# Half of the second layer's gate products move from VectorE to GpSimd, with a second pass on ScalarE

**Trace summary.** How to read it: one execution, slowest core, us unless ns; L and a number is a source line. 1 busy time by engine, 2 the same in 40 slices (tenths; PEclk the granted TensorE clock), 3 DMA queues, 4 the chain that set the end, 5 groups by cost and what they waited for, 6 DMA issues and landing times.

```text
span 2364.5 us, 48601 instructions
## 1 busy us (share of the span) xinstructions
PE 2033.5 (86%) x13758; PEld 1522.2 (64%) x13758; DVE 1946.7 (82%) x4846; ACT 1215.9 (51%) x1950; POOL 668.3 (28%) x1019
## 2 busy tenths in 40 slices
PE   6117999999999997787998988989989889899897
PEld 6104666666666664665777777767767777777776
DVE  5776888888888885346999998998999989999997
ACT  3003555655556555333554655555556555556564
POOL 3012454455544555004031121130311211202110
PEclk9999999999999999898999999999999999999999
DMA  6000111110111100560000000000000000000000
GB/s 242 0 0 25 29 29 30 29 29 27 29 29 30 29 27 19 145 162 10 1 14 8 6 10 7 6 15 2 12 9 5 11 7 6 15 2 12 8 1 10
DMA packets 74098, 64.18 MB, mean 27 GB/s; under 512 B 8208, under 2 KB 70544, under 8 KB 73648
## 3 DMA queue, kind: packets, MB, share of 16 engines
q1 hardware_dynamic: 69744, 53.35, 7.9%
q0 software_dynamic: 4160, 8.53, 1.1%
HBM read 24.49 MB, written 20.58 MB: 19 GB/s over the span
## 4 chain that ended last, share of the span: by engine, by line
PE 21%; DVE 21%; issue 9%; ACT 2%; DVEq 1%; POOL 0%; ACTq 0%; POOLq 0%
DVE s_acc L1570 5%; PE s_ps_d L1904 5%; DVE s_gh L1549 3%; DVE s_fmax L1585 3%; PE s_ps_c L134 3%; PE s_ps_c L136 2%; PE s_ps_c L1822 2%; PE s_ps_c L135 2%; DVE s_cur L1638 1%; PE s_ps_u L134 1%; DVE s_feat L1587 1%; PE s_ps_d L1913 1%; PE s_ps_u L136 1%; PE s_ps_u L135 1%; ACT s_feat L1708 1%
## 5 line engine op out<-in xcount | busy, mean ns | idle before, releaser
L767 DVE TENSOR_REDUCE a_mx<-a_ps_a 128x2 f32<-128x512 f32 x512 | 334.7, 684 | 74.3 <-PE a_ps_a L925 72.2
L1697 ACT ACTIVATE s_h<-s_ps_u,pack 128x512 f32<-128x512 f32 x256 | 176.0, 687 | 279.5 <-PE s_ps_u L136 279.5
L1904 PEld LDWEIGHTS s_ps_d<-s_down,s_h 128*128 128x128 f32 x2048 | 263.2, 191 | 83.4 <-DVE s_acc L1570 57.4
L1904 PE MATMUL s_ps_d<-s_down,s_h 128*128 128x128 f32 x2048 | 277.0, 278 | 38.9 <-DVE s_acc L1570 38.9
L861 ACT ACTIVATE a_ex<-a_ps_s 128x1024 f32<-128x1024 f32 x256 | 261.4, 1022 | 8.9 <-PE a_ps_s L946 8.5
L1702 ACT ACTIVATE s_th<-s_ps_g,s_half_b 128x512 f32<-128x512 f32 x256 | 174.7, 683 | 170.6 <-PE s_ps_g L136 170.1
L925 PE MATMUL a_ps_a<-a_kz,a_qs 128*128 128x512 f32 x512 | 222.5, 466 | 35.5 <-ACT a_full L855 16.7
L1570 DVE SCALAR_TENSOR_TENSOR s_acc<-s_ps_d,s_w,s_acc 128x128 f32<-128x128 f32 x768 | 215.0, 342 | 0.7 <-PE s_ps_d L1904 0.7
L946 PE MATMUL a_ps_s<-a_qm,a_kz 128*128 128x256 f32 x1024 | 209.4, 326 | 0.0
L1549 DVE SCALAR_TENSOR_TENSOR s_gh<-s_ps_g,s_gate_b,s_h 128x512 f32<-128x512 f32 x256 | 190.4, 744 | 11.9 <-issue 11.6
L646 POOL CAST a_upper<-a_full 128x256 fp32r<-128x256 f32 x256 | 114.9, 449 | 297.8 <-ACT a_full L855 213.6
(11 more groups left out here) (339 smaller groups left out, 4585.8 us busy)
## 6 DMA issues: line engine op xcount, KB each, us to landing
a_kz<-a_ks SPq DMA_DIRECT2D x256, 64.0 KB, 2.0
slots_in<-n_zero SPq DMA_DIRECT2D x8, 736.0 KB, 19.3
e_xs<-slots_in SPq DMA_DIRECT2D x23, 256.0 KB, 2.9
e_w<-pack_dram SPq DMA_DIRECT2D x46, 128.0 KB, 2.3
slots_out<-e_y SPq DMA_DIRECT2D x23, 256.0 KB, 2.5
x<-x_dram SPq DMA_DIRECT2D x8, 512.0 KB, 4.3
out_dram<-s_res SPq DMA_DIRECT2D x16, 256.0 KB, 2.3
pack<-pack_dram SPq DMA_DIRECT2D x1, 2656.0 KB, 13.8
```

The lines of the kernel that those rows point to most:

```text
L767: dve.tensor_reduce(mx[:, r.par, t, 4 * g + 2 * jp:4 * g + 2 * jp + 2], ps_a[place % 2][:, :].rearrange("p (h k) -> p h k", h=2), AX.X, AL ...
L1697: act.activation(h[:, x % 2], ps_u[:, :], ACT.Identity, bias=step(x)[1]).then_inc(h_ready, 1)
L1904: last = pe.matmul(ps_d[:, tiles(t)], h2[:, x % 2, tiles(t)], down[:, step(x)[4], :], start=(x == 0 and t == 0) or x >= NS, stop=x >= NS, ...
```

**Starting point.**

- median of 3 executions: 2367.09 us (2365.11 to 2368.47)
- profiled execution: 2366.44 us, span 2364.5 us, mean granted TensorE clock 0.987
- busy over the whole span: PE 2033.5, DVE 1946.7, ACT 1215.9, POOL 668.3 us
- busy from 1600 to 1800 us, in the second layer: PE 183.56, DVE 183.71, ACT 113.75, POOL 36.98 us

**Reference program.**

```python
for j in range(2):
    h = einsum('nh,ehi->eni', xf, exp_Wup) + exp_bup
    h = silu(einsum('eni,eij->enj', h, exp_Wg) + exp_bg) * h
    eo = einsum('eni,eih->enh', h, exp_Wdown) + exp_bdown
    combined = einsum('ne,enh->nh', weights, eo)
    s = silu((xf @ share_Wup + share_bup).reshape(-1, 2, I) @ share_Wg + share_bg) * s
    y = xf + combined + (s @ share_Wdown + share_bdown).sum(axis=1)
    xf = y * rsqrt(mean(y * y) + EPS) * norm_w[j]
```

**Modification.** For odd steps, ScalarE makes tanh as before and adds one to it in a second pass in place; GpSimd multiplies that by the gate product, where VectorE had done both in one operation. In slot k of GpSimd's list the product of step k - 1 stands behind the gathers and the row addition of that slot and ahead of the rest of it: the split of the next input, the two roots and the residual addition. Even steps stay as they were. The semaphore that tells of the finished product becomes two, one for even and one for odd steps.

```diff
+            def silu(r, x):                      # GpSimd
+                pool.wait_ge(gh_ready, 8 * r.b + x + 1 + BASE)
+                pool.wait_ge(th_ready, 8 * r.b + x + 1 + BASE)
+                pool.wait_ge(down_made, 8 * r.b + x - 1 + BASE)
+                pool.tensor_tensor(h2[:, 1], th[:, 1], gh[:, 1], ALU.mult).then_inc(h2_ready[1], 1)
...
                 if nxt and nxt.cyc == 0 and k == 0:
                     add_rows(nxt)
+                r, x = behind(k, 1, prev, run)
+                if r and x % 2:
+                    silu(r, x)
                 if k == 5 and nxt:
                     halve(nxt)
...
                 dve.scalar_tensor_tensor(gh[:, x % 2], ps_g[x % 2][:, :], gate_b[:, x:x + 1], h[:, x % 2],
                                          ALU.add, ALU.mult).then_inc(gh_ready, 1)
+                if x % 2:
+                    return
...
                 dve.scalar_tensor_tensor(h2[:, x % 2], th[:, x % 2], 1.0, gh[:, x % 2],
-                                         ALU.add, ALU.mult).then_inc(h2_ready, 1)
+                                         ALU.add, ALU.mult).then_inc(h2_ready[0], 1)
...
             def tanh(r, x):
                 act.wait_ge(gate_made, 8 * r.b + x + 1 + BASE)
-                act.wait_ge(h2_ready, 8 * r.b + x - 1 + BASE)
+                act.wait_ge(h2_ready[x % 2], 4 * r.b + x // 2 + BASE)
                 act.activation(th[:, x % 2], ps_g[x % 2][:, :], ACT.Tanh, bias=half_b[:, x:x + 1],
-                               scale=0.5).then_inc(th_ready, 1)
+                               scale=0.5).then_inc(th_own if x % 2 else th_ready, 1)
+                if x % 2:
+                    act.wait_ge(th_own, 4 * r.b + x // 2 + 1 + BASE)
+                    act.activation(th[:, 1], th[:, 1], ACT.Copy, bias=1.0).then_inc(th_ready, 1)
...
             def down_step(r, x):
-                pe.wait_ge(h2_ready, 8 * r.b + x + 1 + BASE)
+                pe.wait_ge(h2_ready[x % 2], 4 * r.b + x // 2 + 1 + BASE)
```

More of the change, by code:

```diff
@@ L1295, in second_block @@
         up_made, h_ready, gate_made, th_ready = sem("s_up_made"), sem("s_h_ready"), sem("s_gate_made"), sem("s_th_ready")
-        h2_ready, down_made, acc_step = sem("s_h2_ready"), sem("s_down_made"), sem("s_acc_step")
-        gh_ready = sem("s_gh_ready")
+        down_made, acc_step = sem("s_down_made"), sem("s_acc_step")
+        gh_ready, th_own = sem("s_gh_ready"), sem("s_th_own")
+        h2_ready = [sem("s_h2_even"), sem("s_h2_odd")]
         route, tanh_in, tanh_out, w_ready = sem("s_route"), sem("s_tanh_in"), sem("s_tanh_out"), sem("s_w_ready")
```

**Estimate beforehand.** The prediction took TensorE and VectorE as equally full in the second layer (183.56 and 183.71 of 200 us), each waiting in turn for the other. It summed 2367 - 7 - 12 = 2348 us, range 2322 to 2369.

**Effect.** Run time went up by 1.3%.

The changed kernel takes 2396.84 us, the median of four executions (2390.68 to 2405.29), against 2367.77 us for the kernel before in the same comparison. The ratio is 1.0127, with an interval from 1.0095 to 1.016: it is slower by 29 us, where 2348 us was forecast.

What follows compares the result with a forecast made beforehand.

Steps and rivals of the forecast that it cites:

- The norm gets faster: Norm, second layer: GpSimd's residual addition would come after it; about 1.2 us less in each of 15 runs, 12 us taken.
- Little of the 85 us taken from VectorE lies on the path: Second layer: 120 of 240 (tanh + 1) products at 710 ns leave VectorE, some 85 us; only 7 us counted as gain.
- The reason: Odd products are made in even slots, where VectorE then waits for TensorE's feature product: 0.74 us idle after step 1's.
- ScalarE's second pass falls in gaps: Second layer: ScalarE's extra pass for the moved products runs in gaps where it waits for TensorE.
- GpSimd's order as the way to a slower kernel: Step 5's product stands behind two gathers and a split; TensorE waiting 1 us in half of 32 runs gives 2383 us.
- the sum: Whole kernel: 2367 us less 7 us for the products and 12 us at the norm gives 2348 us.

**Why the prediction was wrong.**

The main cause: GpSimd's multiplications and additions hold up the small VectorE operations of the router, and the change put more of them beside it. The router is the chain of fifteen operations, 128x24 elements and 0.18 us each, that picks the experts for a run; VectorE makes it in the last slot of the run before. GpSimd's product of step 5 stood behind two gathers, so that it ran into the router, and it pushed GpSimd's row addition into it as well. Three operations of 0.18 us became 1.63, 1.03 and 1.31 us, each ending within 0.05 us of a GpSimd operation. Of the four kinds of run (two sides, two cycles) the router of the first (side 0, cycle 0) went from 4.03 to 6.53 us, and that of the last (side 1, cycle 1) from 3.68 to 4.85 us. TensorE, which needs the gate product that VectorE makes right behind the router, stood idle up to 2.9 us at a stretch, and its granted clock fell to 0.50 behind the gap: 51 us of the second layer's loop at half clock, 7 us before. The measured loss of 29 us is in these two kinds of run (24 us and 4 us by their lengths). With GpSimd's order alone changed, so that product and row addition lie ahead of and behind the router, the same work on the same engines took 2347.6 us, ratio 0.9909 to the kernel before.

Point by point, against what the prediction said:

- *The norm gets faster because GpSimd's residual addition no longer runs beside it; 12 us.* Right in mechanism and size. Its operations went from 577 to 338 ns, and TensorE's wait for it from 19.5 to 6.0 us, 13.5 us in all.
- *Little of the 85 us taken from VectorE lies on the path; 7 us.* The reason was right, and even 7 us was too much. In the middle two kinds of run, which GpSimd's row addition does not disturb, the same four products are gone, and the runs are 0.11 and 0.14 us longer; their routers are 0.22 and 0.14 us longer, so that the products gave back some 0.1 us a run at most. The freed time has turned into waiting: VectorE's wait for TensorE's feature products rose from 41.5 to 104.6 us.
- *ScalarE's second pass falls in gaps.* Right: without it the kernel took 2399.5 us, as against 2396.8 us with it.
- *GpSimd's order as the way to a slower kernel: the product of step 5 behind two gathers and a split, TensorE waiting 1 us for it in half the runs, 2383 us.* The place was right and the victim wrong. TensorE waited 2.4 us in all for GpSimd's products. What the late product did was to meet the router. The sum for it was off as well: it puts 16 us on the 2367 us of before and leaves out the 19 us of gains; with them it would be 2364 us, no slower kernel.
- The step that failed is the sum: it took the effect of GpSimd's work on VectorE only as a gain, at the place that GpSimd leaves, and put it at nothing at the places to which that work would go. There it measured 2.50 us more router in each of seven runs and 1.17 us in each of seven others, 26 us, and 44 us more at half clock. The trace of before held the warning, in the slot of the router:

```profile
1718.75 1.27 POOL L1419 TENSOR_TENSOR x<-x,s_yr 128x512 f32 x1 [0.28 <-POOL s_yr L1415]
...
1719.04 1.03 DVE L1526 TENSOR_TENSOR s_gb<-s_g,pack 128x24 f32<-128x24 f32 x1
...
1723.88 0.50 PE L134 MATMUL s_ps_g<-s_x_hi,s_gate_hi 128*128 128x512 f32 x1 [0.98 <-DVE s_gh L1549]
```

A router operation of 0.18 us already took 1.03 us there, and TensorE waited 0.98 us behind that router. GpSimd work that moves later can land on it.

That the kernel with GpSimd's product at the head of its slot comes out at the forecast 2348 us is partly luck. The forecast's gain at the norm is in it (TensorE's wait for it is 6.2 us there), but its 7 us for the products are not; in their place the routers came out shorter than before, 3.22 against 4.03 us and 3.21 against 3.68 us, some 9 us over seven runs of each kind, which the forecast did not count.

How the loss divides between the longer router and the clock was not tested by a run of its own, but runs that differ only in the clock show a price. In the changed kernel, the last kind of run took 40.2 us without a stretch at half clock (three times) and 41.8 to 42.0 us with one of 3.4 us (four times), with routers of 4.8 to 5.0 us in both: 1.6 us a stretch. The router itself is paid in full: with the row addition alone put behind the product, the first kind's router takes 4.63 us against 3.22 us with the product at the head of its slot, and its runs without half clock 42.7 against 41.3 us. An estimate of the whole: the disturbed runs of the first kind last 45.86 us against 40.89 us with the product at the head of its slot, 4.97 us more. Their router is 3.31 us longer (6.53 against 3.22), so some 1.7 us are left for the 5.4 us at half clock, 12 us in seven runs; the last kind has two more stretches than before, 3 us. With 26 us of router, and 13.5 us given back at the norm, that makes 27 to 28 us, beside the 28 us by which these runs grew.

That the longer router alone is enough for the lower clock is shown: with the old kernel and only a longer router (5.73 and 4.65 us in the two kinds of run), 47.8 us of the loop were at half clock and the kernel took 2412.3 us. The size of one gap does not decide it: in the kernel before TensorE stood idle for 2.06 us ahead of 1753.5 us and the clock stayed at 1.00, while with the row addition alone put behind the product 3.4 us at half clock came in three places where the longest gap in the 8 us ahead was 0.9 us. What does decide it is not shown.

The Trainium skill has the rule, on the page "SBUF — State Buffer", section "Who interferes with whom": a VectorE instruction with two inputs in SBUF contends with a GpSimd instruction that reads SBUF, one in a 2-port mode contends with GpSimd too, and whoever issues first holds the shared ports for its whole instruction while the other blocks fully. The trace agrees on the length and the end: 0.18 us became 1.63 us, and the ends of the operations coincide. It does not show the order for that operation, which is recorded as begun at 1407.54 us, 0.29 us ahead of GpSimd's product, and was held all the same; the same offset stands in all seven such runs, and why stays open.

The page "TensorE: Matmul & The Clock Gate" of the Trainium skill says in its Part 1 that the clock goes between 1.2 and 2.4 GHz with how busy the engine has lately been. The trace agrees: the granted clock is 0.50 for 6.6 us behind a gap of 2.87 us, and 1.00 after it.

**What to carry to other kernels.**

Before work goes to GpSimd, look through VectorE's timeline for the operations that grow where a GpSimd operation runs beside them, and find out which of them would stand beside the moved work, and beside the work that is pushed back by it. Time taken from a busy engine was worth nothing here where that engine next waits for its partner; time added to a chain for which TensorE waits was paid in full, and again where the clock fell. When GpSimd must do such work, its order is a lever: here three lines moved to the head of a slot took the kernel from 2396.8 to 2347.6 us.

**What the runs showed of the hardware.**

Which VectorE operations GpSimd holds up goes by the operation and its operands. Durations in the traces of before and of the changed kernel (medians, or the longest where that is said), alone and where a GpSimd multiplication, addition, subtraction or cast on 128x512 elements ran beside them:

| VectorE operation | tensor operands | alone, ns | beside GpSimd, ns |
|---|---|---|---|
| router's tensor_tensor, 128x24 | two in SBUF | 182 | up to 1636 |
| (tanh + 1) product, scalar_tensor_tensor 128x512 | two in SBUF | 692 | up to 1486 |
| norm, tensor_scalar 128x128 | one in SBUF, result in SBUF | 337 | median 819, up to 1303 |
| router's tensor_reduce, 128x24 | one in SBUF, result in SBUF | 178 | 178 (four cases) |
| weighted sum, scalar_tensor_tensor 128x128 | one in SBUF, one in PSUM | 341 | 341 |
| feature subtraction, tensor_tensor 128x1024 | one in SBUF, one in PSUM | 1224 | 1224 |
| feature maximum, tensor_reduce 128x1024 | one in PSUM | 1224 | 1225 |

Both operations with two tensors in SBUF were held, those with one of two in PSUM were not. With one tensor in SBUF the norm's was held and the reduction was not.

In the changed kernel GpSimd's own product stayed between 1269 and 1304 ns in all 128 cases. Its gathers did not hold the router: with the product first in its slot, 68 of the router's two-input operations ran beside a gather; all but two kept their 0.18 us, and those took 0.24 and 0.26 us.
